# A four-layer graph network on one core: one opening stage, and the zero fill of a dense matrix spread over the first attention slots

## The chip, the core and the metric

The kernel runs on one core of one Trainium2 chip. The metric is the device time of one execution in microseconds (us); lower is better. The engines are PE (matmul), DVE (vector), ACT (scalar), POOL (GpSimd, which here issues indirect DMAs) and SP (which issues plain DMAs). All DMAs are moved by 16 DMA engines.

## What is computed

3125 nodes with 128 features and E = 53125 edges (src, dst), sorted by dst, one self loop per node. Four residual layers, each closed by a layer norm. Only the first two matter here:

```python
# layer 0: attention over the edges, softmax over the edges that enter one node
h = X @ W_in + b_in
q = (h @ Wq + bq) * 0.25;  k = h @ Wk + bk;  v = h @ Wv + bv      # 8 heads of 16
score = sum_d q[dst] * k[src]                                     # per edge and head
out0 = segment_sum(softmax_by_dst(score) * v[src], dst)
x = layernorm(x + out0)
# layer 1: ten propagation steps
for _ in range(10):
    h = 0.9 * segment_sum(edge_weight * h[src], dst) + 0.1 * x
x = layernorm(x + h)
# layers 2 and 3: a second attention and a tensor product over the same edges
```

## The kernel before

**The order of the work.** `build` (L1580) runs the stages one after the other; a stage ends in a barrier of all engines. They are `prepare` (L94), `attention_tables` (L367), the attention `stream_softmax` (L505), `finish_layer` (L1032) as "fin0", `propagate` (L1173), and then layers 2 and 3, which the change does not touch.

**The dense matrix.** `propagate` works on a dense 3200 x 3200 matrix `d.A` in device memory: 25 blocks of 128 rows of 12.8 KB (1600 KB a block), and 104 further rows (1300 KB, "extra") for sums that cross a border between groups. It has to be zero before edge weights are written into it. Those 26 writes of zeros come from an SBUF tile `zeros` and are the fill: `fill` (L1628 to L1632) and `fill_extra` (L1624 to L1626). ACT issues 4 blocks in `prepare`, SP the other 21 and the extra rows in `attention_tables`, through `beside`: 4 first, 2 after each quad of table rows, the rest at the end. That stage ends with a wait for all 26 (`sp.wait_ge(filled, ...)`).

**`prepare`** loads index arrays (SP), makes constants (POOL), and derives from them on DVE the one-hot offsets, keys, cells and split weights. It writes the arrays `brk` and `key` back to device memory.

**`node_tables`** (L223), called by `attention_tables`, makes q and kv rows for 28 tiles of 128 nodes in 7 quads: DVE copies x into a staging tile, PE transposes, ACT copies, PE multiplies with W_in, ACT adds the bias, PE multiplies with Wq|Wk|Wv, DVE adds the bias (L302), SP stores q and kv rows (L272).

**The attention** handles the edges in 104 slots of 512. For each slot SP loads four windows of q rows (L601) and one broadcast row of keys (L605) into buffers four deep, POOL gathers kv rows (L632, four DMAs, three slots ahead), and PE, ACT and DVE do the rest, software-pipelined over some four slots. On DVE the order of one slot g is a fixed list: product and scores of g+1, message of g, accumulation of g-1, `total_weight` of g+1, `repeated` of g+2 (L741, which waits for key row g+2), the running maxima of g+1. SP's opening is: breaks part 0 (L611), loads of slot 0, breaks part 1 (L611, 3072 KB), loads of slots 1 to 3, and then a loop. ACT waits for both parts of the breaks before its first instruction.

**The scatters.** A "part" is one group of 512 edges whose weights POOL writes into `d.A` with four indirect DMAs (L500, `scatter_half`: two at a time). Of 104 parts, 70 (`BESIDE_GATHERS`) are spread evenly over the attention's slots, 10 (`BESIDE_FINISH`) stand in fin0, the last 24 at the start of `propagate`. There SP loads row block k as soon as the parts that can touch it have landed (L1241); `c.need`, the table it looks in, is made by DVE at the start of the attention (L884 to L889).

Of the kernel before, what the change touches and what calls it, by code (L numbers as in the profile page):

```python
# [24 lines left out]
P = 128  # L25
N = 3125
E = 53125
D = 128
# [15 lines left out]
FIRST_FILLS, QUAD_FILLS = 4, 2  # L44
BESIDE_GATHERS, BESIDE_FINISH = 70, 10
# [48 lines left out]
def prepare(nc, d, c, zeros, fill):  # L94


    with Stage(nc, "prep") as s:
# [16 lines left out]
        loaded, zeroed, made, iotas, ones, chained, brk_ready, key_ready, stored = (  # L114
            s.sem(n) for n in ("loaded", "zeroed", "made", "iotas", "ones", "chained", "brk_ready", "key_ready",
                               "stored"))
        block = s.block()
        LOADS = (16 + S) * 16

        @block.sync  # L120
        def _(sp):
# [12 lines left out]
            sp.dma_start(c.group_bases[:], d.group_bases).then_inc(loaded, 16)  # L134
            sp.wait_ge(zeroed, 2)
            sp.dma_start(d.brk[EP:EP + 1].rearrange("(p r) -> p r", p=1), end[:]).then_inc(stored, 16)
            sp.dma_start(c.x[:], d.x.rearrange("(t p) f -> p t f", p=P)).then_inc(stored, 16)
            sp.wait_ge(brk_ready, 1)
            sp.dma_start(d.brk[0:EP].rearrange("(p c) -> p c", p=P), brk[:]).then_inc(stored, 16)
            sp.wait_ge(key_ready, 1)  # L140
            sp.dma_start(d.key.rearrange("(p c) -> p c", p=P), key[:]).then_inc(stored, 16)
            sp.wait_ge(loaded, LOADS)
            sp.wait_ge(stored, 16 * 4)

        @block.scalar
        def _(act):
            act.wait_ge(zeroed, 2)
            fill(act, 0, FIRST_FILLS)

        @block.gpsimd  # L150
        def _(pool):
# [4 lines left out]
            nc.gpsimd.iota(grow[:], pattern=[[1, NG], [0, G]], base=NC, channel_multiplier=0).then_inc(iotas, 1)  # L156
            nc.gpsimd.iota(c.block_ends[:], pattern=[[P, TN]], base=P, channel_multiplier=0).then_inc(iotas, 1)
            nc.gpsimd.iota(trash_i[:], pattern=[[P, T * S]], base=TRASH, channel_multiplier=1).then_inc(iotas, 1)
# [6 lines left out]
            pool.wait_ge(made, 2)  # L165

        @block.vector
        def _(dve):
            count = [0]

            def chain(*instructions):
                for instruction in instructions:
# [4 lines left out]
            nc.vector.memset(zeros[:], 0.0).then_inc(zeroed, 1)  # L177
            nc.vector.memset(end[:], -MASK).then_inc(zeroed, 1)
            dve.wait_ge(iotas, 5)
            dve.wait_ge(made, 2)  # L180
            by_stream = c.ident[:].rearrange("p (s r) -> p s r", s=S)
            chain(nc.vector.tensor_copy(c.iota[:], iota_i[:]), nc.vector.tensor_copy(c.pid[:], pid_i[:]),
                  nc.vector.tensor_copy(c.trash[:], trash_i[:]),
                  nc.vector.tensor_reduce(c.of_stream[:], by_stream, AX, ALU.add),
                  nc.vector.tensor_reduce(c.fold[:], c.ident[:].rearrange("p (s r) -> p r s", s=S), AX, ALU.add))
            dve.wait_ge(loaded, LOADS)

# [5 lines left out]
            dve.wait_ge(key_ready, 1)  # L193

# [4 lines left out]
                  nc.vector.tensor_tensor(c.cell[:], c.key[:], c.trash[:], ALU.subtract))  # L199
            chain(nc.vector.scalar_tensor_tensor(c.cell[:], row[:], float(NC), c.cell[:], ALU.mult, ALU.add))  # L200
# [4 lines left out]
                  nc.vector.tensor_copy(first_base[:], by_slot[:, 0:1]), nc.vector.tensor_copy(cross_f[:], c.crossing[:]))  # L205
# [9 lines left out]
            chain(*[nc.vector.tensor_scalar(tile, tile, 1.0, MASK, ALU.subtract, ALU.mult) for tile in flat[0:2]])  # L215

            for k in range(3):
                chain(nc.vector.tensor_copy(c.w_parts[:, :, k], w[:]))
                if k < 2:
                    chain(nc.vector.tensor_tensor(w[:], w[:], c.w_parts[:, :, k], ALU.subtract))  # L220


def node_tables(nc, c, s, loads, fix, w_row, stores, hidden=None, b_row=None, beside=None,  # L223
                clean=()):
# [37 lines left out]
    def _(sp):  # L262
# [3 lines left out]
        if beside:  # L266
            beside(sp, "first")

        def store(q, i, b):
            sp.wait_ge(rows_ready, q * Q + 2 * Q)  # L270
            for table, a, z in stores:
                sp.dma_start(table[bass.ds(q * (Q * P), Q * P), :].rearrange("(t p) f -> p t f", p=P),  # L272
                             rows[b][:, :, a:z]).then_inc(stored[b], 16)
            if beside:
                beside(sp, "rows", q)
# [4 lines left out]
        if beside:  # L280
            beside(sp, "last")

    @block.vector
    def _(dve):
# [10 lines left out]
        def out(q, i, b):  # L295
            dve.wait_ge(stored[b], (i + 1) * (16 * len(stores)))
            for t in tiles:
                dve.wait_ge(multiplied, q * Q + (t + 1))
                if b_row is None:
                    nc.vector.tensor_copy(rows[b][:, t, :], p_rows[t][:]).then_inc(rows_ready, 1)  # L300
                else:
                    nc.vector.tensor_tensor(rows[b][:, t, :], p_rows[t][:], b_row[:],  # L302
                                            ALU.add).then_inc(rows_ready, 1)
# [61 lines left out]


def attention_tables(nc, d, c, fill, fill_extra, filled):  # L367

    with Stage(nc, "qkv") as s:
        w_in = s.sb("w_in", [P, D])  # L370
        b_in = s.sb("b_in", [P, 1])
        w_qkv = s.sb("w_qkv", [P, 3 * D])
        b_qkv = s.sb("b_qkv", [P, 3 * D])
        loads = [(w_in[:], d.W_in), (b_in[:], d.b_in.rearrange("(p o) -> p o", o=1))]
        for n, (w, b) in enumerate(((d.Wq, d.bq), (d.Wk, d.bk), (d.Wv, d.bv))):
            loads += [(w_qkv[:, n * D:(n + 1) * D], w), (b_qkv[:, n * D:(n + 1) * D], bc(b, 0, P))]

        def finish(chain):

            chain(nc.vector.tensor_scalar(w_qkv[:, 0:D], w_qkv[:, 0:D], 0.25, None, ALU.mult))  # L380
            chain(nc.vector.tensor_scalar(b_qkv[:, 0:D], b_qkv[:, 0:D], 0.25, None, ALU.mult))

        def beside(sp, when, quad=None):

            if when == "first":
                fill(sp, FIRST_FILLS, FIRST_FILLS)
            elif when == "rows":
                fill(sp, quad * QUAD_FILLS + 2 * FIRST_FILLS, QUAD_FILLS)
            else:
                done = 2 * FIRST_FILLS + QUAD_FILLS * (TX // 4)  # L390
                fill(sp, done, TN - done)
                fill_extra(sp)
                sp.wait_ge(filled, 16 * (TN + 1))

        node_tables(nc, c, s, loads, Fix(lambda chain: None, finish), w_qkv,
                    [(d.q_rows, 0, D), (d.kv_rows, D, 3 * D)], (w_in, b_in), b_qkv, beside,
                    [c.acc[:], c.den[:]])
# [91 lines left out]

def scatter_half(pool, d, c, g, half):  # L490
# [14 lines left out]
def stream_softmax(nc, d, c, name, H, window, table, V0, scatter):  # L505
# [6 lines left out]
    with Stage(nc, name) as s:  # L512
# [43 lines left out]
        if scatter:  # L556
# [6 lines left out]
            before = s.sb("before", [1, TN, NG])  # L563
            need_f = s.sb("need_f", [1, TN])
            keyed = [s.sem(f"keyed{b}") for b in ring]
            same_ready, chosen, added, targets, sums, needed = (s.sem(n) for n in (
                "same_ready", "chosen", "added", "targets", "sums", "needed"))
# [27 lines left out]
        def _(sp):  # L595
# [13 lines left out]
            for part, (a, z) in enumerate(((0, EARLY * P + 1), (EARLY * P + 1, T * P + 1))):  # L609
# [3 lines left out]
                if part == 0:  # L613
                    load(0, 0)
            for b in ring[1:]:
# [1089 lines left out]
```

## Time and profile before

| | us |
|---|---|
| median of 3 runs (lowest to highest) | 3942.52 (3941.44 to 3942.9) |
| the profiled execution | 3941.83 |
| its span, first to last instruction | 3940.1 |
| mean granted TensorE clock, share of full speed | 0.846 |

Busy shares of the span: PE 79%, DVE 51%, POOL 43%, ACT 29%. These are means over stages with different limits, so the profile is read stage by stage: a row of a table of windows gives, for one stretch, how long each engine was busy, how many instructions it ran, the granted TensorE clock, the share of time the DMA engines were busy and what they moved. A row of a time line gives start, length, engine, line, what is written from what, and in brackets how long the engine had been idle before it and what ended that. A queue's name ends in q: SPq is SP issuing DMAs.

### The profile page before, as it was taken

Reading aid. Unit: us, or ns where it says so; the run is one execution under the profiler, and the core shown is the slowest. Engines: PE = TensorE matmul, PEld = TensorE weight load, DVE = VectorE, ACT = ScalarE, POOL = GpSimd, SP = SyncE. Lnnn points to the kernel's source line nnn. Section 1 sums busy time; section 2 is a strip of 40 time slices with the busy share of each in tenths; the row PEclk is TensorE's granted clock in tenths of the full one; section 3 lists DMA queues with packets and bytes.
Section 4 is the critical chain, followed back from the end, with each engine's and each line's share of the span. In section 5 each row is a group of like instructions: output and inputs, shape, how many; then the busy total and the mean of one; then the engine's idle time right before and its main releaser. Section 6 shows DMA issues by size and latency. Waiting matters only on the chain. (4 is left out here: it accounts for less than half of the span.)

```text
span 3940.1 us, 65834 instructions
## 1 busy us (share of the span) xinstructions
PE 3114.5 (79%) x17457; PEld 2168.0 (55%) x17457; DVE 2016.6 (51%) x6194; ACT 1127.8 (29%) x3700; POOL 1705.5 (43%) x1688
## 2 busy tenths in 40 slices
PE   2177777777758799999999999945777774899987
PEld 1066666666654355555555555524555553888886
DVE  3299999999960000000000000046999985777775
ACT  1043333333320000000000000026888853333332
POOL 1277777777757200000000000016777750777774
PEclk9566666666669899999999999977877777899998
DMA  8944444444308785575567556614333321555453
GB/s 317 303 123 117 117 117 117 117 117 117 112 6 295 220 300 201 208 283 191 202 222 268 191 202 236 250 39 93 75 76 76 76 48 61 149 137 138 137 137 92
DMA packets 279463, 619.26 MB, mean 157 GB/s; under 512 B 111661, under 2 KB 196195, under 8 KB 251024
## 3 DMA queue, kind: packets, MB, share of 16 engines
q1 hardware_dynamic: 198336, 445.31, 33.2%
q0 software_dynamic: 80480, 166.61, 15.8%
q10 hardware_dynamic: 576, 6.55, 0.4%
q8 instruction: 24, 0.39, 0.0%
q14 instruction: 47, 0.39, 0.0%
HBM read 557.59 MB, written 60.70 MB: 157 GB/s over the span
## 5 line engine op out<-in xcount | busy, mean ns | idle before, releaser
L1321 PE MATMUL prop_p_h<-prop_ring,all_acc 128*128 128x448 f32 (+1 forms) x2520 | 952.9, 538 | 4.3 <-DMA prop_ring<-scratch_A 4.3
L1321 PEld LDWEIGHTS prop_p_h<-prop_ring,all_acc 128*128 128x128 f32 x2520 | 475.7, 190 | 462.6 <-issue 456.4
L1370 DVE SCALAR_TENSOR_TENSOR all_acc<-prop_p_h,all_acc 128x448 f32<-128x448 f32 (+1 forms) x70 | 43.5, 622 | 1167.6 <-PE prop_p_h L1321 1162.7
L250 POOL MEMSET all_acc<- 128x13312 f32 (+1 forms) x3 | 28.0, 9342 | 1325.9 <-POOLq L66 1325.9
L1534 PE MATMUL tp_p_sum<-tp_pick,tp_msg 128*128 128x128 f32 x4160 | 492.1, 278 | 70.9 <-DVE tp_msg L1489 70.8
L632 POOL DMA_INDIRECT attn_gat<-scratch_kv_rows,all_index x416 | 416.9, 1002 | 255.6 <-issue 221.9
L1534 PEld LDWEIGHTS tp_p_sum<-tp_pick,tp_msg 128*128 128x128 f32 x4160 | 474.5, 193 | 88.9 <-issue 75.2
L632 POOL DMA_INDIRECT gat_gat<-scratch_xw_rows,all_index x416 | 410.8, 987 | 189.9 <-issue 127.7
L1438 POOL DMA_INDIRECT tp_gat<-scratch_tp_rows,all_index x416 | 420.9, 1012 | 166.2 <-issue 104.5
L500 POOL DMA_INDIRECT scratch_A<-matrix_add,matrix_to x416 | 408.0, 981 | 173.0 <-issue 122.8
L1400 ACT COPY all_acc<-prop_p_t 128x512 f32<-128x512 f32 (+1 forms) x70 | 37.8, 540 | 1345.8 <-PE prop_p_t L1297 1345.8
L1321 PE MATMUL prop_p_h<-prop_kept,all_acc 128*128 128x448 f32 (+1 forms) x560 | 219.7, 545 | 21.4 <-DMA prop_kept<-scratch_A 19.4
L944 PE MATMUL attn_p_exp<-attn_win,attn_pick_t 128*128 128x128 f32 x832 | 208.5, 432 | 3.2 <-ACT attn_pick_t L668 0.8
L741 DVE SCALAR_TENSOR_TENSOR attn_same<-attn_key_row,all_key,attn_earlier 128x128 bf16<-128x128 f32 (+3 forms) x416 | 205.5, 550 | 6.1 <-DMA attn_key_row<-scratch_key 2.8
L944 PEld LDWEIGHTS attn_p_exp<-attn_win,attn_pick_t 128*128 128x128 f32 x832 | 184.8, 327 | 18.9 <-issue 16.7
L1000 PE MATMUL attn_p_sum<-attn_pick,attn_msg 128*128 128x128 f32 x832 | 187.0, 401 | 1.1 <-DVE attn_msg L827 1.1
L1000 PEld LDWEIGHTS attn_p_sum<-attn_pick,attn_msg 128*128 128x128 f32 x832 | 181.0, 319 | 1.5 <-DVE attn_msg L827 1.5
L1321 PEld LDWEIGHTS prop_p_h<-prop_kept,all_acc 128*128 128x128 f32 x560 | 104.2, 192 | 115.4 <-issue 115.4
L1000 PE MATMUL gat_p_sum<-gat_pick,gat_msg 128*128 128x128 f32 x832 | 158.9, 351 | 0.0
L977 PE MATMUL attn_p_den<-all_w_parts,attn_same 128*128 (+1 forms) x1040 | 74.9, 170 | 105.6 <-DVE attn_same L741 105.4
L654 ACT ACTIVATE attn_away<-all_iota,all_back 128x128 f32<-128x128 f32 x416 | 133.1, 397 | 86.4 <-DMA attn_brk<-scratch_brk 86.4
L700 ACT ACTIVATE attn_decay<-attn_step_up 128x1 f32<-128x1 f32 x104 | 21.1, 203 | 476.8 <-DVE attn_step_up L798 476.8
(255 smaller groups left out, 4840.3 us busy)
## 6 DMA issues: line engine op xcount, KB each, us to landing
prop_ring<-scratch_A SPq DMA_DIRECT2D x180, 1600.0 KB, 7.9
scratch_A<-start_zeros SPq DMA_DIRECT2D x21, 1600.0 KB
attn_win<-scratch_q_rows SPq DMA_DIRECT2D x416, 64.0 KB
attn_key_row<-scratch_key SPq DMA_DIRECT2D x104, 256.0 KB
prop_kept<-scratch_A SPq DMA_DIRECT2D x8, 1600.0 KB
attn_gat<-scratch_kv_rows,all_index POOLq DMA_INDIRECT x416
scratch_A<-matrix_add,matrix_to POOLq DMA_INDIRECT x416
gat_gat<-scratch_xw_rows,all_index POOLq DMA_INDIRECT x416
```

The source lines that it names most:

```text
L500: pool.indirect_dma_start(d.A.rearrange("(n o) -> n o", o=1), bass.IndirectOffsetOnAxis(ap=c.to[:, g * G + t:g * G + t + 1], axis=0), c.ad ...
L632: pool.indirect_dma_start(gat[b][:, t, :], None, table, bass.IndirectOffsetOnAxis(ap=c.index[:, ahead * S + t:ahead * S + t + 1], axis=0)) ...
L654: nc.scalar.activation(away[:, t, :], c.iota[:], ACT.Abs, bias=c.back[:, bass.ds(g * S + t, 1)]).then_inc(awayed, 1)
L741: nc.vector.scalar_tensor_tensor(same[t][:], key_row[b][:, 0:(t + 1) * P], c.key[:, bass.ds(g * G + t, 1)], earlier[:, (G - 1 - t) * P:], ...
L944: last = nc.tensor.matmul(p_exp[:, t, :], pick_t[b % 2][:, t, :], win[b][:, t, :], start=True, stop=True)
L977: last = nc.tensor.matmul(p_add[b % 2][:, t, :], same[u][:, t * P:(t + 1) * P], c.w_parts[:, bass.ds((turn * RING + b) * G + u, 1), :], st ...
L1000: nc.tensor.matmul(p_sum[b % 2][:, t, :], msg[b % 2][:, t, :], pick[b][:, t, :], start=True, stop=True)
L1321: last = nc.tensor.matmul(p_chunk[n], h[:, k, :], rows[:, a:z], start=k == 0, stop=ends)
L1370: nc.vector.scalar_tensor_tensor(ht[:, a:z], p_chunk[n], 1.0 - ALPHA, x01[:, a:z], ALU.mult, ALU.add).then_inc(evacuated, 1)
L1400: nc.scalar.copy(h[:, a:z, :], p_t[:, 0:z - a, :]).then_inc(h_ready, 1)
L1438: pool.indirect_dma_start(gat[b][:, t, :], None, d.tp_rows, bass.IndirectOffsetOnAxis(ap=c.index[:, g * G + t:g * G + t + 1], axis=0)).the ...
L1534: last = nc.tensor.matmul(p_sum[b % 2][:, t, :], msg[b % 2][:, t, k, :], pick[b][:, t, :], start=k == 0, stop=k == 4)
```

## The change

1. `prepare` and `attention_tables` become one stage, `begin`. x and the weights come through ACT's queue while SP loads the index arrays; the quads of table rows run on PE and ACT without the staging copy, and DVE does its preparation between the quads. `c.need` is made here too.
2. The fill is cut into 26 units (unit 0 the extra rows, unit n block n-1), all issued by SP. Six lie in `begin`; the other 20 lie in the attention, one behind the loads of each of the first 20 slots. Unit n is issued after unit n-2 has landed.
3. A part's scatters wait on POOL until the blocks that they can touch are zero; in the first 21 slots POOL issues one part per four slots, later more per slot. 66 parts instead of 70 lie beside the gathers, so 28 instead of 24 are left for `propagate`.
4. Breaks part 1 is issued after the loads of slot 2, and ACT waits for a part only before the slot that reads it.

```diff
-FIRST_FILLS, QUAD_FILLS = 4, 2
-BESIDE_GATHERS, BESIDE_FINISH = 70, 10
+FIRST_FILLS, FILLS = 6, TN + 1
+BESIDE_GATHERS, BESIDE_FINISH = 66, 10
...
+def begin(nc, d, c):
...
             sp.wait_ge(zeroed, 2)
...
+            fill_unit(sp, d, c, 0)
+            fill_unit(sp, d, c, 1)
             sp.wait_ge(brk_ready, 1)
...
+            for q in range(QUADS):
+                sp.wait_ge(rows_ready, (q + 1) * Q)
+                for table, a, z in ((d.q_rows, 0, D), (d.kv_rows, D, 3 * D)):
+                    sp.dma_start(table[q * Q * P:(q + 1) * Q * P, :].rearrange("(t p) f -> p t f", p=P),
+                                 rows[q % 2][:, :, a:z]).then_inc(stored[q % 2], 16)
+                if q + 2 < FIRST_FILLS:
+                    fill_unit(sp, d, c, q + 2)
...
+def fill_unit(sp, d, c, n):
+    if n >= 2:
+        sp.wait_ge(c.fill_done[n % 2], 16 * (n // 2))
+        sp.sem_inc(c.filled, 1)
+    if n == 0:
+        sp.dma_start(d.A[NC * NC:TRASH].rearrange("(p r) -> p r", p=NG), c.zeros[0:NG, :]).then_inc(c.fill_done[0], 16)
+    else:
+        rows = d.A[(n - 1) * (P * NC):n * (P * NC)].rearrange("(p r) -> p r", p=P)
+        sp.dma_start(rows, c.zeros[:]).then_inc(c.fill_done[n % 2], 16)
...
+def scattered_by(slot):
+    late = FILLS - FIRST_FILLS + 1
+    if slot <= late:
+        return 2 * ((slot + RING - 1) // RING)
+    begun = 2 * ((late + RING - 1) // RING)
+    return begun + (2 * BESIDE_GATHERS - begun) * (slot - late) // (NG - 1 - late)
...
-            for b in ring[1:]:
-                load(0, b)
-            with sp.Fori(1, NG // RING) as turn:
+            for turn in range(unrolled):
+                for b in ring:
+                    load(turn, b)
+                    if turn * RING + b == 2:
+                        load_breaks(1, EARLY * P + 1, T * P + 1)
+                    if scatter and FIRST_FILLS + turn * RING + b < FILLS:
+                        fill_unit(sp, d, c, FIRST_FILLS + turn * RING + b)
...
-                while scatter and g >= 0 and issued * NG < (g + 1) * 2 * BESIDE_GATHERS:
+                while scatter and issued < scattered_by(g):
                     part, half = issued // 2, issued % 2
                     if half == 0:
+                        pool.wait_ge(c.filled, min(1 + (part + 1) * G, FILLS))
                         pool.wait_ge(targets, part + 1)
```

**SP, opening of the attention.** Names: `attn_win` a window of q rows, `attn_key_row` the keys of a slot, `attn_brk` the breaks, `scratch_A` the dense matrix. Before, from breaks part 0 to the first loads of slot 1:

```order
L611 DMA attn_brk<-scratch_brk 32x1025 x4
...
L601 DMA attn_win<-scratch_q_rows 128x128
L605 DMA attn_key_row<-scratch_key 128x512
L611 DMA attn_brk<-scratch_brk 32x12288 x4
L481 TENSOR_LOAD all_stream_bases
L482 ISA
```

Now, from the same place to the first loads of slot 3:

```order
L707 DMA attn_brk<-scratch_brk 32x1025 x4
...
L697 DMA attn_win<-scratch_q_rows 128x128
L701 DMA attn_key_row<-scratch_key 128x512
L350 DMA scratch_A<-fill_zeros 128x3200
...
L701 DMA attn_key_row<-scratch_key 128x512
L707 DMA attn_brk<-scratch_brk 32x12288 x4
L350 DMA scratch_A<-fill_zeros 128x3200
L567 TENSOR_LOAD all_stream_bases
L568 ISA
```

The windows and the key row of slots 0, 1 and 2 now each have a fill of 1600 KB behind them; the large breaks part moved from behind slot 0 to behind slot 2, and one fill stands between it and the loads of slot 3. This goes on with one fill per slot up to slot 19.

**POOL, from the first gathers of the attention.** `attn_gat` is a slot's gather, `scratch_A` a scatter. Before:

```order
L632 DMA attn_gat<-scratch_kv_rows,all_index 128x256 x16
L500 DMA scratch_A<-matrix_add,matrix_to 10626048x1 x4
L632 DMA attn_gat<-scratch_kv_rows,all_index 128x256 x4
L500 DMA scratch_A<-matrix_add,matrix_to 10626048x1 x2
L632 DMA attn_gat<-scratch_kv_rows,all_index 128x256 x4
```

Now:

```order
L738 DMA attn_gat<-scratch_kv_rows,all_index 128x256 x20
L598 DMA scratch_A<-matrix_add,matrix_to 10626048x1 x4
L738 DMA attn_gat<-scratch_kv_rows,all_index 128x256 x16
L598 DMA scratch_A<-matrix_add,matrix_to 10626048x1 x4
L738 DMA attn_gat<-scratch_kv_rows,all_index 128x256 x16
```

In the first 21 slots four scatters stand behind 16 gathers, where two or four stood behind 4; after them two or four stand behind each 4, a little more often four than before. At the start of `propagate` 112 scatters stand in a row, where it was 96.

**DVE, in the opening stage.** `begin_rows` is a quad's table rows; the others are the preparation. Now:

```order
L275 TENSOR_TENSOR begin_rows<-begin_p_rows,begin_b_qkv 128x384 x4
L328 CAST all_w_parts<-begin_w 128x416
L330 TENSOR_TENSOR begin_w<-begin_w,all_w_parts 128x416
...
L275 TENSOR_TENSOR begin_rows<-begin_p_rows,begin_b_qkv 128x384 x4
L332 TENSOR_TENSOR begin_below<-begin_group_bases,begin_block_ends 1x2600
L275 TENSOR_TENSOR begin_rows<-begin_p_rows,begin_b_qkv 128x384 x4
L334 TENSOR_REDUCE begin_need_f<-begin_below 1x25
L335 CAST all_need<-begin_need_f 1x25
```

The preparation, which stood in a stage of its own ahead of the quads, now stands between them, and the table of needs behind the last two.

## Rows read from the trace of the kernel before

**Rows 1.** Windows: length; busy of PE, PEld, DVE, ACT, POOL; clock, DMA share, GB/s.

```profile
0.00:157.40 157.40, 33.67 (x98) 16.70 (x98) 38.92 (x74) 12.32 (x17) 17.28 (x15) 0.83 0.87 336
157.40:190.60 33.20, 3.28 (x23) 2.88 (x23) 9.56 (x21) 4.67 (x13) 16.93 (x16) 0.50 0.92 216
190.60:1130.80 940.20, 700.70 (x4474) 577.51 (x4472) 869.18 (x2820) 355.24 (x1132) 676.10 (x680) 0.65 0.40 112
```

**Rows 2.** Windows of the opening stages.

```profile
100.00:120.00 20.00, 4.37 (x8) 2.00 (x8) 3.05 (x7) 0.00 (x0) 0.00 (x0) 0.60 1.02 400
120.00:140.00 20.00, 0.00 (x0) 0.00 (x0) 0.00 (x0) 0.00 (x0) 0.00 (x0) 0.50 1.01 411
```

**Rows 3.** SP queue's waits, 0 to 260 us: total, times, longest.

```profile
SPq L63 <- DMA scratch_A<-start_zeros: 22.0, 1, 22.0
```

**Rows 4.** Time line of SP, from the last fill to slot 2's key row.

```profile
132.83 1.27 SPq L1626 DMA_DIRECT2D scratch_A<-start_zeros  x1
157.38 1.72 SPq L611 DMA_DIRECT2D attn_brk<-scratch_brk  x4
...
162.46 2.55 SPq L611 DMA_DIRECT2D attn_brk<-scratch_brk  x4
...
168.77 10.10 SPq L601 DMA_DIRECT2D attn_win<-scratch_q_rows  x4
178.91 3.17 SPq L605 DMA_DIRECT2D attn_key_row<-scratch_key  x1
```

**Rows 5.** Time line of DVE in the opening stages and at the attention's start.

```profile
29.26 0.59 DVE L188 TENSOR_TENSOR prep_cross<-prep_prv,prep_cur 128x416 f32<-128x416 int32 x1 [24.03 <-DMA all_group_bases<-in_group_bases]
...
61.65 2.49 DVE L302 TENSOR_TENSOR qkv_rows<-qkv_p_rows,qkv_b_qkv 128x384 f32<-128x384 f32 x4 [5.17 <-PE qkv_p_rows L351]
...
161.49 2.85 DVE L887 TENSOR_REDUCE attn_need_f<-attn_before 1x25 f32<-1x2600 f32 x1
...
190.57 0.69 DVE L765 TENSOR_TENSOR attn_prod<-attn_p_exp,attn_gat 128x512 f32<-128x512 f32 x1 [20.60 <-PE attn_p_exp L944]
...
206.68 0.35 DVE L741 SCALAR_TENSOR_TENSOR attn_same<-attn_key_row,all_key,attn_earlier 128x128 bf16<-128x128 f32 x1
```

**Rows 6.** Window 20 to 40 us, where DVE runs most of the preparation.

```profile
20.00:40.00 20.00, 0.00 (x0) 0.00 (x0) 10.19 (x29) 0.00 (x0) 0.00 (x0) 1.00 0.66 224
```

**Rows 7.** First instruction of ACT in the attention.

```profile
184.47 1.28 ACT L654 ACTIVATE attn_away<-all_iota,all_back 128x128 f32<-128x128 f32 x4 [86.41 <-DMA attn_brk<-scratch_brk]
```

**Rows 8.** Windows: attention's start, its steady part, first propagation step.

```profile
160.00:180.00 20.00, 0.00 (x0) 0.00 (x0) 7.01 (x13) 0.00 (x0) 15.50 (x15) 0.50 0.96 205
600.00:800.00 200.00, 150.70 (x958) 124.46 (x956) 185.89 (x603) 76.44 (x243) 148.96 (x150) 0.66 0.41 116
1240.00:1260.00 20.00, 20.00 (x55) 10.22 (x54) 0.00 (x0) 0.00 (x0) 15.21 (x16) 1.00 0.91 313
...
1320.00:1340.00 20.00, 13.74 (x42) 6.31 (x40) 0.00 (x0) 0.00 (x0) 1.97 (x2) 0.99 0.94 221
```

**Rows 9.** Attention messages, one per slot: ns min/median/max, first and last start.

```profile
L827 DVE TENSOR_TENSOR attn_msg<-attn_gat,attn_p_back x104: 671/687/690, 197.4 to 1116.6; 128x512 f32<-128x512 f32 x104
```

**Rows 10.** Waits from 600 to 800 us: POOL's and DVE's.

```profile
POOL attn_gat L632 <- issue: 25.3, 83, 0.3
...
POOL attn_gat L632 <- DVE attn_msg L827: 8.7, 7, 1.5
```

**Rows 11.** The page's groups of gathers and scatters: count | busy, mean ns.

```profile
L632 POOL DMA_INDIRECT attn_gat<-scratch_kv_rows,all_index x416 | 416.9, 1002 | 255.6 <-issue 221.9
...
L500 POOL DMA_INDIRECT scratch_A<-matrix_add,matrix_to x416 | 408.0, 981 | 173.0 <-issue 122.8
```

**Rows 12.** Scatters in `propagate`, 1186 to 1310 us: first and last start.

```profile
L500 POOL DMA_INDIRECT scratch_A<-matrix_add,matrix_to x96: 965/969/979, 1186.7 to 1307.7; - x96
```

**Rows 13.** Time line of PE at the end of the first propagation step.

```profile
1341.08 1.82 PE L1348 MATMUL prop_p_t<-prop_ring,all_same_row 104*104 104x448 f32 x2 [4.96 <-DMA prop_ring<-scratch_A]
```

More of the change, by code:

```diff
@@ L91, in bc @@
     return ap.unsqueeze(axis).to_broadcast(shape[:axis] + [n] + shape[axis:])
[L94 to L97 removed]
+def begin(nc, d, c):
+    with Stage(nc, "begin") as s:
         names = ("cur", "prv", "src", "src_t", "dst_t", "before_t", "to_node", "from_node", "after", "grow", "trash_i")
@@ L220, in _, with node_tables @@
                     chain(nc.vector.tensor_tensor(w[:], w[:], c.w_parts[:, :, k], ALU.subtract))
-def node_tables(nc, c, s, loads, fix, w_row, stores, hidden=None, b_row=None, beside=None,
-                clean=()):
+            out(5)
+            chain(nc.vector.tensor_tensor(below[:], bc(group_bases[:], 1, TN), bc(block_ends[:], 2, NG), ALU.is_lt))
+            out(6)
+            chain(nc.vector.tensor_reduce(need_f[:], below[:], AX, ALU.add))
+            chain(nc.vector.tensor_copy(c.need[:], need_f[:]))
+def fill_unit(sp, d, c, n):
[7 more added lines that the diff above has]
+        sp.dma_start(rows, c.zeros[:]).then_inc(c.fill_done[n % 2], 16)
+def node_tables(nc, c, s, loads, fix, w_row, stores, hidden=None, clean=()):
     width, Q = w_row.shape[1], 4
@@ L298, in out @@
                 dve.wait_ge(multiplied, q * Q + (t + 1))
[L299 to L303, printed above, removed]
+                nc.vector.tensor_copy(rows[b][:, t, :], p_rows[t][:]).then_inc(rows_ready, 1)
         def quad(q, i, b):
@@ L364, in __init__ @@
         self.clear, self.finish = clear, finish
[L367 to L397, printed above, removed]
 def gat_tables(nc, d, c):
@@ L722, in slot @@
                         stage(*later(turn, b, k))
-            for part in two:
-                act.wait_ge(brk_in[part], S * 16)
             pipeline(act, slot, 3)
@@ L898, in chain @@
                 dve.wait_ge(chained, count[0])
-            if scatter:
-                dve.wait_ge(needed, 3)
             dve.wait_ge(topped, NG)
@@ L1618, in build @@
         c.trash = s.sb("trash", [P, T * S])
-        def start():
-            with Stage(nc, "start") as first:
-                zeros = first.sb("zeros", [P, NC])
-                filled = first.sem("filled")
-                def fill_extra(engine):
-                    rows = d.A[NC * NC:TRASH].rearrange("(p r) -> p r", p=NG)
-                    engine.dma_start(rows, zeros[0:NG, :]).then_inc(filled, 16)
-                def fill(engine, block, count):
-                    for k in range(count):
-                        rows = d.A[bass.ds((block + k) * (P * NC), P * NC)].rearrange("(p r) -> p r", p=P)
-                        engine.dma_start(rows, zeros[:]).then_inc(filled, 16)
-                prepare(nc, d, c, zeros, fill)
-                attention_tables(nc, d, c, fill, fill_extra, filled)
-        start()
         with Stage(nc, "matrix") as matrix:
@@ L1641, in build @@
             c.landed = matrix.sem("landed")
-            stream_softmax(nc, d, c, "attn", 8, d.q_rows, d.kv_rows, D, True)
+            c.fill_done = [matrix.sem(f"fill_done{b}") for b in range(2)]
+            c.filled = matrix.sem("filled")
+            with Stage(nc, "fill") as filling:
+                c.zeros = filling.sb("zeros", [P, NC])
+                begin(nc, d, c)
+                stream_softmax(nc, d, c, "attn", 8, d.q_rows, d.kv_rows, D, True)
             finish_layer(nc, d, c, "fin0", copies=S, divide=(0.0, 8, "(d h)"),
```

179 lines of the change are left out of this document (131 added, 48 removed).

## The prediction

> **What bounds the kernel now.** I read the stages first. The opening stages take 157.4 us, the DMA engines are busy 87% of them and PE 33.7 us in all; 33.2 us follow in which the attention fills its pipeline at a DMA share of 0.92; then its slots run at 0.40 [rows 1]. The reader should see two neighbours, one full of DMA and one with room. Within the opening, from 100 to 140 us the DMA share is 1.01 to 1.02 at 400 to 411 GB/s while the engines fall silent [rows 2], and SP then waits 22.0 us for the last fill and nothing else [rows 3]; the attention's first DMA goes out at 157.38 [rows 4]. So the opening is as long as its 41 MB of zeros. The attention's first 33 us are bounded by the breaks: ACT does nothing until 184.47, when the large part has landed [rows 7]. In the steady slots DVE is the bound: 185.9 of 200 us busy [rows 8], one message every (1116.6 - 197.4)/103 = 8.92 us [rows 9]. POOL is close behind: it waited for DVE only 8.7 us in 200, about 0.39 a slot [rows 10].
>
> **The opening without its fills.** The loads are 4.74 MB: eleven index arrays of 208 KB, x with 1792, seven weight and bias tiles of 64, and small ones. At the stage's mean 336 GB/s [rows 1] they need 14 us; before, beside ACT's four fills, DVE had the last of them at 29.26 [rows 5]. ACT's fills are gone, SP still issues its twenty loads one by one: I take 20, between the two ends. From there two chains run side by side.
> DVE: seven quads at 2.49 [rows 5] are 17.4, the preparation 10.2 (29 instructions, the busy time from 20 to 40 us) [rows 6], the table of needs two instructions of 2.85 [rows 5] and a cast, 6.1; with some 5 us for the lead that PE needs ahead of the first quad and for handing p_rows to and fro, 38.7, which ends at 59.
> DMA: fills 0 to 5 (1300 + 5 x 1600 KB), breaks and keys (312 KB), seven quads of 768 KB are 15.3 MB; at 400 GB/s [rows 2] 38 us, which ends at 58. The staging copy and DVE's chains cost nothing more, as these two hide one another.
> The last stores must land, and the stage must close: the last quad stands behind the one before, 1.6 MB or 4 us, then 3 for landing and barrier, an estimate. The attention starts at 66 instead of 157.4: **-91.4**. Ends: 60 (loads after 14) and 75 (loads after 29.3).
>
> **The attention's start.** ACT now starts at once, since it waits only for the 64 KB parts. But DVE's order puts `repeated` of slot 3 into slot 1, and it needs key row 3. Before, that instruction ran at 206.68 [rows 5], 49.3 after the stage began, on DVE's own chain. Now key row 3 stands in SP's queue behind three fills, the large breaks part and three slots' loads. Before, the breaks landed 27.1 us after the stage began (157.38 to 184.47), with two slots' loads and most of the 16 first gathers beside them; and the queue behind them was held: the next windows took 10.10 us to issue and their key row 3.17 [rows 4]. I add three fills of 1.64 MB at 400 GB/s, 12.3; two more slots' loads, 0.5 MB each at the 205 GB/s of that stretch [rows 8], 5.1; and 2 for landing: 47 after the start. So the quick start of ACT is taken back by key row 3, and the gain is 49.3 - 47: **-2.3**. Ends: the 12.6 MB that go before at 400 GB/s with the first 5 us of issue, 36; at 205 GB/s, 61.
>
> **Fills beside the slots.** From slot 4 on, each slot moves 256 KB of windows, 256 of keys, 512 of gathers and a fill of 1600: 2.69 MB. To keep 8.92 us it needs 301 GB/s. The nearest row is the first propagation step, where 1600 KB transfers also run beside POOL's indirect DMAs: 313 GB/s at a share of 0.91 [rows 8]. The shares say the same: 0.41 in the slots, and a fill of 4.1 us adds 0.46, 0.87 in all. A load is issued four slots ahead and a gather three, so a delay of one fill is covered: **0**. The cover is gone if the rate falls under 301; at the lowest saturated row, 205 [rows 8], a slot would take 13.1 us and 17 slots lose 71. Both ends are kept.
> The scatter waits cost nothing either: part p, issued at POOL's slot 4p+1, needs 4p+5 units, and SP confirms those at its slot 4p, which runs up to four slots ahead. If SP fell behind by those slots, the gathers queued behind the wait on POOL would be late next, and DVE's products with them.
> The Trainium skill ("DMA: Bandwidth & Descriptors", Issuing engines are not separate DMA queues) says that DMAs of SP, ACT and POOL all run on the same 16 engines and interleave. By that rule taken alone, moving 20 fills to another stage moves their 82 us along, and the sum below would be 3946. The row with 0.41 speaks for room instead.
>
> **Slots after the fills.** POOL issues 132 halves in the attention instead of 140, but only 12 of them in the first 21 slots; then 1.46 halves a slot instead of 1.35. A gather costs 1.002 busy [rows 11] and 0.30 of issue [rows 10], a scatter 0.981 and 0.30. A slot's 4 gathers and 2.69 scatters were 8.66 us; with 2.93 scatters they are 8.96. That is 0.04 over DVE's pace, over 82 slots **+3**. Ends: 0, and +29 (the 0.39 of waiting turns out to be needed: 9.27 a slot).
>
> **The first propagation step.** Four more parts are 16 scatters. 96 took (1307.7 - 1186.7)/95 = 1.274 each [rows 12], so the last is issued 20.4 us later. PE began the border sums at 1341.08, after a wait for the extra rows [rows 13], 33.4 after the last scatter was issued, so this chain sets the end of the step. Behind the last scatters come block 23, the tail, the extra rows and POOL's two gathers, 5.1 MB. At that stretch's 221 GB/s [rows 8] they need 23 us, and 3 to land: 26 of the 33.4 are needed, 7.4 can be saved, since block 22 will be in by then: **+13**. Ends: +3 (at 313 GB/s) and +20.4 (nothing saved).
>
> **The sum.** -91.4 - 2.3 + 0 + 3 + 13 = -77.7. The profiled execution took 3941.83, 0.7 under the median of the runs: **3864**. About 0.2% or 8 us is what a measurement of this kernel can tell from no change.
>
> **Rivals.**
> 1. *The start is quick* (0.13). If key row 3 is not held, DVE goes by its own chain, with its first product 13 us after the start at the latest (6.1 from ACT's first instruction, as before, 184.47 to 190.57 [rows 5, 7], and slot 0's gathers, four at 1.3 and their landing), and `repeated` of slot 3 another 16.1 later, as before [rows 5]. For: only 27.1 us were needed before with the breaks ahead. Against: the held queue [rows 4]. That is 29 after the start, 18 earlier: 3846.
> 2. *Fills stretch the slots* (0.12). For: 205 to 221 GB/s in two stretches that mix kinds of transfers [rows 8], and 216 in the pipeline's filling [rows 1]. At the middle between 216 and 313, 264 GB/s, a slot takes 10.2 and 17 slots cost 21: 3885.
> 3. *POOL becomes the bound* after slot 21 (0.10). For: 8.96 against 8.92. Against: it waits 0.39 a slot now. With the upper end, 26 more: 3890.
> 4. *The fill is moved, not hidden* (0.04). The change then does not do what it says: its 20 fills of 4.1 us, 82 us, come back in the slots, by the shared engines or because POOL's scatter waits hold its gathers: 3864 + 82 = 3946, no difference. It needs a share near 1.0 where 0.40 stands [rows 1]. This is what the Trainium skill's rule above ("DMA: Bandwidth & Descriptors", Issuing engines are not separate DMA queues) would give if it were all.
> 5. *Slower* (0.03): on SP's queue a slot's windows and key row stand behind a fill; if fills drain so slowly that each slot waits for its own loads, the slots go at the queue's pace. It decides at 8.92 + 86/17 = 14.0 us a slot, 192 GB/s, over 17 slots: 3950 and more. The lowest saturated row, 205, is not far off, but it holds the breaks' transfers, which land once.
>
> **The numbers.** Forecast 0.58, rivals as given. Faster: 0.58 + 0.13 + 0.12 + 0.10 = 0.93; same 0.04; slower 0.03. The range takes in the forecast with the ends of opening and propagation, and rivals 1 to 3 at their prices: 3840 to 3890.
>
> **What would show it.** First attention DMA at 60 to 75 us; `repeated` of slot 3 waiting for a DMA of the key row, some 47 later; a DMA share of about 0.87 at 8.9 us a slot until slot 20, and POOL without waits for fills; then 8.9 to 9.0 a slot with hardly a wait of POOL for messages; 112 scatters in `propagate`, its border sums some 13 later after the first scatter than before. I am wrong if slots with fills run at 10 us or more, or if the opening ends behind its fills after 80 us.

## The result, and the profile after

The changed kernel takes 3858.43 us (median of four runs, 3853.44 to 3862.6), the kernel before, with one more run, 3942.71; the ratio is 0.9782, 95% interval 0.9765 to 0.9799. Forecast were 3864 and a range of 3840 to 3890. The profiled execution took 3853.44 (span 3851.7), 5.0 under its median.

Windows of the kernel after, columns as in [rows 1]: the opening, the attention's start up to `repeated` of slot 3, the slots with fills, the rest of the slots.

```profile
0.00:62.60 62.60, 34.12 (x98) 18.60 (x98) 37.52 (x70) 9.69 (x16) 17.15 (x15) 0.92 0.92 321
62.60:114.50 51.90, 16.97 (x100) 13.42 (x101) 19.34 (x66) 13.97 (x41) 27.94 (x28) 0.53 0.95 287
114.50:260.00 145.50, 106.57 (x686) 87.97 (x684) 129.95 (x422) 52.65 (x168) 72.65 (x74) 0.65 0.85 305
260.00:1030.80 770.80, 579.54 (x3675) 477.54 (x3673) 715.28 (x2311) 293.75 (x935) 571.08 (x579) 0.65 0.40 112
```

The opening shrank from the 157.4 us of [rows 1] to 62.6, and a third stretch is there that before had no like: slots at a DMA share of 0.85 instead of 0.40. SP's time line at the attention's start (compare [rows 4]) and DVE's ([rows 5]):

```profile
62.63 2.50 SPq L707 DMA_DIRECT2D attn_brk<-scratch_brk  x4
...
85.75 0.42 SPq L701 DMA_DIRECT2D attn_key_row<-scratch_key  x1
...
87.58 22.13 SPq L697 DMA_DIRECT2D attn_win<-scratch_q_rows  x4
```

```profile
114.52 0.35 DVE L850 SCALAR_TENSOR_TENSOR attn_same<-attn_key_row,all_key,attn_earlier 128x128 bf16<-128x128 f32 x1 [15.31 <-DMA attn_key_row<-scratch_key]
...
148.66 1.12 DVE L954 SCALAR_TENSOR_TENSOR all_acc<-all_acc,attn_back,attn_p_sum 128x128 f32 x4 [0.94 <-issue]
```

Key row 3 was issued at 85.75 and DVE got it at 114.52, 51.9 after the stage began. Behind it the queue was held: the next windows took 22.13 to issue, where it was 10.10 before ([rows 4]). The row at 148.66 shows an idle of 0.94 ahead of an accumulation, with no engine named.

Messages of slots 2 and 16 in the kernel before, then in the changed one. The 14 slots between them took 125.5 us and now take 132.0, that is 8.97 and 9.43 a slot:

```profile
211.94 0.69 DVE L827 TENSOR_TENSOR attn_msg<-attn_gat,attn_p_back 128x512 f32<-128x512 f32 x1
...
337.48 0.67 DVE L827 TENSOR_TENSOR attn_msg<-attn_gat,attn_p_back 128x512 f32<-128x512 f32 x1
```

```profile
119.73 0.68 DVE L936 TENSOR_TENSOR attn_msg<-attn_gat,attn_p_back 128x512 f32<-128x512 f32 x1
...
251.70 0.68 DVE L936 TENSOR_TENSOR attn_msg<-attn_gat,attn_p_back 128x512 f32<-128x512 f32 x1
```

All messages (one per slot, [rows 9]), and PE at the start and end of the first propagation step ([rows 13]):

```profile
L936 DVE TENSOR_TENSOR attn_msg<-attn_gat,attn_p_back x104: 672/687/690, 85.5 to 1030.8; 128x512 f32<-128x512 f32 x104
```

```profile
1100.33 4.67 PE L1436 MATMUL prop_p_h<-all_ident,all_x 128*128 128x128 f32 x25 [25.29 <-PEq L66]
...
1266.82 1.82 PE L1448 MATMUL prop_p_t<-prop_ring,all_same_row 104*104 104x448 f32 x2 [4.68 <-DMA prop_ring<-scratch_A]
```

The lead over the kernel before (how much earlier the same instruction starts in the profiled execution) can be read at each such place. It is 94.75 us at the attention's first DMA, 92.2 at `repeated` of slot 3 and at the message of slot 2, 85.8 at slot 16's message, 85.8 at the last message, 85.7 at the start of `propagate`, 74.3 at its border sums, 71.9 at the end of the ten steps. Then it grows: 78.9 at the second message of layer 2's attention, 83.0 at its last, 88.4 at the end.

So four things took some of the gain back (key row 3 2.6, slots with fills 6.4, border sums 11.4, the rest of the steps 2.3), and layers 2 and 3 added 16.5 that the prediction did not have.

### The profile page after: what moved, and what is told of

Same layout as the page of the kernel before. It is cut to its first block and busy times, and to the rows that moved or that the text cites. A ratio compares the mean times of both kernels' runs of the same rounds, so it can differ in the third digit from the quotient of the medians.

```text
span 3851.7 us, 65740 instructions
## 1 busy us (share of the span) xinstructions
PE 3116.7 (81%) x17457; PEld 2169.2 (56%) x17457; DVE 2009.2 (52%) x6187; ACT 1125.3 (29%) x3699; POOL 1692.4 (44%) x1688
## 5 line engine op out<-in xcount | busy, mean ns | idle before, releaser
L379 POOL MEMSET all_acc<- 128x13312 f32 (+1 forms) x2 | 16.8, 8418 | 1288.5 <-POOLq L66 1288.5
L1421 PEld LDWEIGHTS prop_p_h<-prop_kept,all_acc 128*128 128x128 f32 x560 | 104.8, 193 | 114.5 <-issue 114.5
L1557 ACT ACTIVATE tp_pick<-tp_away 128x512 f32<-128x512 f32 x104 | 65.5, 630 | 318.0 <-PE tp_p_sum L1634 317.8
```

The costliest lines, as they stand in the source:

```text
L1421: last = nc.tensor.matmul(p_chunk[n], h[:, k, :], rows[:, a:z], start=k == 0, stop=ends)
L1557: nc.scalar.activation(pick[b][:], away[:].rearrange("p (t e) -> p t e", t=G), ACT.Relu, scale=-1.0, bias=1.0).then_inc(picked, 1)
```

## The experiments

Eleven kernels ran. Of each the ratio to the kernel before is given with its 95% interval; that of the changed kernel is 0.9782 (0.9765 to 0.9799).

**Layer 2's attention, old order.** It uses the same function, so the change's fourth part is in it too. Edit:

```diff
-                    if turn * RING + b == 2:
+                    if turn * RING + b == (2 if scatter else 0):
                         load_breaks(1, EARLY * P + 1, T * P + 1)
...
+            if not scatter:
+                for part in two:
+                    act.wait_ge(brk_in[part], S * 16)
             pipeline(act, slot, 3)
```

> The changed kernel, but in the second attention (layer 2) the breaks' large part stands behind slot 0's loads again and ACT waits for both parts before its first instruction; the first attention keeps the new order. Theory A: the change's fourth part also worked there and was missed in the prediction. Then ACT's first wait on the breaks in that stage goes from 5.9 us back to about 30, its first message comes about 15 us later after the stage's start than in the changed kernel (22.3), and 7 to 11 us of that last to the end: 3865 to 3870 us. Theory B: the gathers swallow the early start, and the gain seen there was scatter between executions: within 3 us of the changed kernel, 3858.

Measured: 3866.11, ratio 0.9807 (0.9792 to 0.9822). Time line of ACT, its first instruction in layer 2's attention, changed kernel (where only the barrier, PEq L66, holds it) and then this run:

```profile
2582.44 1.28 ACT L761 ACTIVATE gat_away<-all_iota,all_back 128x128 f32<-128x128 f32 x4 [5.86 <-PEq L66]
```

```profile
2612.69 1.28 ACT L761 ACTIVATE gat_away<-all_iota,all_back 128x128 f32<-128x128 f32 x4 [31.62 <-DMA gat_brk<-scratch_brk]
```

The messages there, in the kernel before and then in the same order:

```profile
L827 DVE TENSOR_TENSOR gat_msg<-gat_gat,gat_prob x104: 682/684/693, 2690.8 to 3223.0; 128x512 f32<-128x512 f32 x104
```

```profile
L936 DVE TENSOR_TENSOR gat_msg<-gat_gat,gat_prob x104: 682/684/693, 2604.7 to 3140.0; 128x512 f32<-128x512 f32 x104
```

```profile
L941 DVE TENSOR_TENSOR gat_msg<-gat_gat,gat_prob x104: 682/683/693, 2625.9 to 3153.7; 128x512 f32<-128x512 f32 x104
```

The wait for the breaks is back. The stage began at 2586.91 here and at 2582.42 in the changed kernel, so its last message is 566.8 after its start instead of 557.6 (570.1 before, where the stage began at 2652.89). The medians differ by 7.7, and their intervals just overlap; the length of the stage is clearer, as all ten other runs, with the new order there, have 555.0 to 559.6. Theory A holds: some 9 us.

**The fourth part alone**, put into the kernel before (breaks part 1 behind slot 2's loads, ACT's waits per part):

> The kernel before with the fourth part of the change alone: the breaks' large part behind the loads of slot 2, ACT waiting for a part only before the slot that reads it, in both attentions. Theory A: without the three fills (4.9 MB, 12 us at 400 GB/s) ahead of it, key row 3 lands some 12 us earlier after the stage's start than in the changed kernel, so the DVE instruction repeated of slot 3 starts 40 us after it (before: 49.3, changed: 51.9), and the second attention gains 7 to 11: 3942.5 - 9 - 9 = 3924, with 3918 to 3930. Theory B: key row 3 is held by the breaks just as long as ACT was, and nothing lasts in the second attention: 3938 to 3942.

Measured: 3926.70, ratio 0.9958 (0.9943 to 0.9973). `repeated` of slot 3 stood at 200.70, 41.3 after the stage began at 159.44 (49.3 before), and layer 2's last message 559.6 after its stage's start (570.1 before). Theory A holds at both places.

**Fills four slots later.** Edit: unit n goes behind the loads of slot n - 2 instead of n - 6, and POOL's schedule shifts by four slots:

```diff
-                    if scatter and FIRST_FILLS + turn * RING + b < FILLS:
-                        fill_unit(sp, d, c, FIRST_FILLS + turn * RING + b)
+                    unit = FIRST_FILLS + turn * RING + b - LATER
+                    if scatter and FIRST_FILLS <= unit < FILLS:
+                        fill_unit(sp, d, c, unit)
```

> The changed kernel with the twenty fills of the attention four slots later (behind the loads of slots 4 to 23), POOL's scatters shifted alike; the breaks stay behind slot 2. Theory A: the three fills ahead of key row 3 cost their transfer: repeated of slot 3 starts about 40 us after the stage's start instead of 51.9, and about 12 us last: 3844 to 3849. Theory B: it is the large breaks part and the gathers that hold the key row, and the fills only go by beside them: 48 to 52 after the start, and 3855 to 3860. Theory C: the hold moves to the first slots with fills, behind which the gain is lost: early at slot 3, but message 16 no earlier than in the changed kernel (251.7), and 3855 to 3860.

Measured: 3845.64, ratio 0.9757 (0.9743 to 0.9770). The stage began at 66.00, and `repeated` of slot 3 came 42.3 later at 108.31, with 2.72 of waiting for its key row. Theory A holds: three fills ahead of that row cost some 10 us there. The medians differ by 12.8; in the profiled execution, which is 6.0 over its median, the last message came only 5.2 earlier after the start (963.0 instead of 968.2).

**Fills four slots later, and the large breaks part behind slot 4's loads:**

```diff
-                    if turn * RING + b == 2:
+                    if turn * RING + b == (4 if scatter else 2):
```

> As the run with the fills four slots later, and the large breaks part of the first attention behind the loads of slot 4 as well. Theory A: nothing large stands ahead of key row 3 then, DVE goes by its own chain, repeated of slot 3 starts about 29 us after the stage's start (as worked out for a quick start), and 20 to 23 us last: 3834 to 3839. Theory B: the 16 to 20 gathers and four slots' loads alone, about 12 MB in descriptors of 512 bytes to 1 KB, hold it: 38 to 42 after the start, no better than with the fills moved alone. Theory C: breaks and fills then collide in slots 4 to 7 and take the gain back: 3848 or more.

Measured: 3839.62, ratio 0.9739 (0.9725 to 0.9754). The stage began at 66.73; DVE, without a wait:

```profile
95.73 0.35 DVE L852 SCALAR_TENSOR_TENSOR attn_same<-attn_key_row,all_key,attn_earlier 128x128 bf16<-128x128 f32 x1
```

That is 29.0 after the start, the quick start of the first rival. The fourth message stands 48.8 after the start instead of 65.5, the last one 952.4 instead of 968.2. Theory A holds, with 16 to 19 us rather than 20 to 23. The 12 MB of theory B were too many: 20 gathers of 128 KB and four slots' loads of 512 KB are 4.7 MB.

**70 parts beside the gathers** (`BESIDE_GATHERS` 66 to 70):

> The changed kernel with 70 parts of scatters beside the gathers, as before, instead of 66 (24 instead of 28 are left at the start of propagate). In the changed kernel POOL still waits 1.0 us for messages in 200 us of steady slots. Theory A: POOL is at its limit there; a slot's 4 gathers and 3.12 scatters at 1.30 and 1.28 us are 9.20 against 8.97, so 82 slots lose 15 to 19; the border sums come 11 to 13 earlier after the stage's start; together 3862 to 3867. Theory B: the issue times on POOL give way, the slots stay at 8.97, and the 11 to 13 of the propagation remain: 3845 to 3849.

Measured: 3846.22, ratio 0.9762 (0.9747 to 0.9777). From PE's start in `propagate` to the border sums it took 151.5 (1106.18 to 1257.71) instead of 166.5; before it was 155.1. The slots kept their pace up to message 80 (763.9 after the start in the changed kernel, 764.2 here) and only then fell behind, 4.5 us by the last message. So B by the total, but A's arithmetic was not wrong: POOL runs ahead of DVE, and for 60 slots that lead paid. POOL issued the last gather of slot 20 30.4 us before that slot's message, and that of slot 75 16.1 before; in the changed kernel it is 30.7 and 28.8. DVE waited for no gather from 300 to 700 us and 9.0 us for gathers from 700 to 1030.

**DVE's register load earlier.** `find_bases` loads the slot's window bases from SBUF into registers, and the accumulation needs them. Edit:

```diff
-                order = [(1, product), (1, scores), (0, message), (-1, find_bases), (-1, accumulate),
+                order = [(1, product), (1, scores), (-1, find_bases), (0, message), (-1, accumulate),
...
```

> The changed kernel with DVE's register load of a slot's bases (find_bases) one place earlier in its list, ahead of message instead of behind it. Theory A: the idle that the trace books as issue before accumulate (0.43 to 0.94 us a slot beside fills, 0.25 without) is the time that this register load takes to come back; it goes under 0.1, slots with fills go back to about 8.97 from 9.4, the first 20 gain 6; the others gain up to 0.25 a slot, as far as POOL lets them (it has 1.0 us in 200): 3845 to 3852. Theory B: the idle has another cause (PE's sums, the instruction stream): it stays before accumulate, and the time is 3856 to 3861. Theory C: a fixed delay moves with the load to the place before message: no change of the total either.

Measured: 3835.73, ratio 0.9735 (0.9722 to 0.9749). DVE's largest wait from 600 to 800 us (total, times, longest), changed kernel and this run:

```profile
DVE all_acc L954 <- issue: 5.1, 19, 0.3
```

```profile
DVE attn_prod L874 <- DMA attn_gat<-scratch_kv_rows,all_index: 12.2, 8, 2.9
```

The idle before the accumulation is gone; beside the fills 1.9 us of it stand ahead of `message` now. Messages 4 to 20 took 140.4 instead of 150.0, messages 28 to 60 279.8 instead of 287.5: 8.74 a slot, 0.24 less. That pace lasts as long as POOL's lead: from 300 to 500 us DVE waits for no gather, from 500 to 1000 it waits 23.0 us for them, and messages 60 to 100 go at 9.03 a slot, where the changed kernel has 8.99. From there on POOL is the bound. Theory A holds, and gained more than I gave it: the last message came 949.3 after the start instead of 968.2.

**All fills in the opening** (the last 17 behind the quads, none in the attention):

> The changed kernel with all 26 fills in the opening stage (the last 18 behind the quads), none in the attention; so the merged stage without the spread fill. Theory A: the twenty fills cost 4.1 us each there, the attention starts 75 to 82 later; its start is as quick as with the breaks moved alone (message 3 at 55 after the start instead of 65.5) and the slots 4 to 20 take 144 instead of 150: 3858 + 79 - 10 - 6 = 3921, with 3914 to 3928. So moving the fill beside the slots would be worth some 60 and merging the two stages some 10 to 15. Theory B: the opening has room beside its DVE chain, and the fills cost it under 60: 3900 or less.

Measured: 3913.26, ratio 0.9930 (0.9915 to 0.9945). The attention began at 132.87, 70 later, so the twenty fills cost 3.5 us each there (425 GB/s from 80 to 120 us). The fourth message came 59.7 after the start. Merging the stages, with the rest of the change, is worth 28 us; spreading the fill some 55 more.

**Fills read from device memory** instead of the SBUF tile:

```diff
-        sp.dma_start(rows, c.zeros[:]).then_inc(c.fill_done[n % 2], 16)
+        source = c.zeros[:] if n < FIRST_FILLS else d.zero
+        sp.dma_start(rows, source).then_inc(c.fill_done[n % 2], 16)
```

`d.zero` is written once in the opening, from the SBUF tile.

> The changed kernel with the twenty fills of the attention read from a zeroed array in device memory (written once in the opening, 1.6 MB, 4 us) instead of the SBUF tile. Theory A: it is the reading of SBUF by the DMA engines that slows DVE's register load; then the idle before accumulate goes back to 0.25 to 0.3 in slots 4 to 16, and a slot there to 8.97 if the transfers keep up: 3853 to 3860. Theory B: any DMA traffic of this density slows it: idle 0.5 to 0.9 and slots of 9.4 as in the changed kernel: 3858 to 3866. Theory C: reading and writing device memory halves the rate, slots wait for their key rows and windows, 10 us or more: 3875 and up.

Measured: 3860.73, ratio 0.9797 (0.9783 to 0.9812). The register loads themselves stand in the trace; their duration in ns (least/median/most), on DVE's queue. Changed kernel beside fills (120 to 250 us), then in steady slots (600 to 800 us):

```profile
L567 DVEq TENSOR_LOAD <-all_stream_bases x13: 344/947/1058, 128.1 to 242.7; - x13
```

```profile
L567 DVEq TENSOR_LOAD <-all_stream_bases x23: 341/343/351, 602.1 to 799.7; - x23
```

This run, beside fills:

```profile
L569 DVEq TENSOR_LOAD <-all_stream_bases x14: 341/346/369, 127.2 to 243.6; - x14
```

At a DMA share of 1.03 (140 to 200 us), the load is as quick as in steady slots, DVE's idle before accumulations from 110 to 260 us is 3.6 instead of 9.4, and messages 4 to 16 take 9.0 a slot instead of 9.5. Theory A holds: it is the reading of SBUF by the fills. The total does not gain: the attention began only at 67.11, 4.5 later, and `repeated` of slot 3 came 55.1 after that instead of 51.9.

**Three edits together** (fills and breaks later, register load earlier):

> Three edits together on the changed kernel: fills four slots later, the first attention's large breaks part behind slot 4, and DVE's register load ahead of message. If the gains add (about 17 and 18 us): 3821 to 3826. If the earlier start is lost because POOL bounds the slots (it already makes DVE wait 12.2 us for gathers in 200 with the load moved): 3830 to 3836.

Measured: 3832.26, ratio 0.9722 (0.9709 to 0.9735). The second case: gains do not add, POOL takes the difference. From 300 to 1000 us DVE waits 36.4 us for gathers, with the register load alone 23.0. It is the fastest kernel of the study, though not shown faster than the register load alone.

**The same with POOL's parts dealt out anew** (59 by the steady slots, 5 behind the last gathers):

> As the run with both, and POOL's parts dealt out anew: 59 instead of 66 by the steady slots, 5 more behind the last gathers, where POOL is idle in the changed kernel (24.5 us before fin0's first scatter), 64 in all; so 30 instead of 28 are left for propagate. Theory A: POOL bounds the slots at 8.74; with 2.6 scatters a slot it needs 8.53, 80 slots gain some 16, propagate loses 6: some 10 us under the run with both. Theory B: DVE or PE bound at 8.7 as well: 0 to 6 slower than it.

Measured: 3837.67, ratio 0.9732 (0.9719 to 0.9746), by the medians 5 slower than the run with the three edits; the intervals overlap. POOL's scatters from 980 us on, first and last start, the run with the three edits and then this one:

```profile
L599 POOL DMA_INDIRECT scratch_A<-matrix_add,matrix_to x172: 965/969/1151, 980.4 to 1220.6; - x172
```

```profile
L601 POOL DMA_INDIRECT scratch_A<-matrix_add,matrix_to x181: 965/969/1044, 979.6 to 1220.3; - x181
```

And the messages of both:

```profile
L938 DVE TENSOR_TENSOR attn_msg<-attn_gat,attn_p_back x104: 670/686/690, 83.2 to 1009.2; 128x512 f32<-128x512 f32 x104
```

```profile
L940 DVE TENSOR_TENSOR attn_msg<-attn_gat,attn_p_back x104: 671/686/690, 84.7 to 976.8; 128x512 f32<-128x512 f32 x104
```

The last message came 32 us earlier, the last scatter at the same time. POOL has 832 indirect DMAs to issue in attention, fin0 and `propagate` together, and where it issues one behind the other, their order does not change when the last is out. The total lies where theory B had it, but not for its reason: the slots did get faster (messages 28 to 60 at 8.63 a slot, and DVE waits for no gather), so theory A was right about the slots. Neither theory had named the end of POOL's list. The border sums began at 1250.33, 30.0 after the last scatter was issued, and at 1244.68 or 24.1 after it in the run with the three edits; why that tail is longer was not tried.

**Two fills in the opening instead of six:**

> The changed kernel with 2 instead of 6 fills in the opening stage and 24 instead of 20 in the attention. The prediction put the opening's DVE chain at 39 us and its transfers at 38, hiding one another. Theory A: with 6.5 MB or 16 us of transfers less, DVE's chain (need ends at 60.3 in the changed kernel) still sets the end: the attention starts no more than 4 us earlier (58 to 65), four slots more carry a fill (+2), 3855 to 3862. Theory B: the transfers set it, and DVE waits for them through the stores: the attention starts 10 to 16 earlier, 3842 to 3850.

Measured: 3849.31, ratio 0.9760 (0.9745 to 0.9775). The attention began at 55.84, 6.8 earlier: between the theories, with a total that theory B had. In the changed kernel DVE stands still ahead of each of the last three quads: 3.25 us with no engine named, 1.87 and 1.44 for the stores of its rows, 6.6 in all. With two fills none of the three is there. Four fills are 16 us of transfers, and about half of it lay on the path.

## Why the prediction was right or wrong

**The opening (-91.4): right in size, not in its reason.** The attention was to start at 66. In the eight profiled executions that have the changed kernel's opening unedited it starts at 62.6 to 66.7. "The two hide one another" was wrong: with four fills less the stage ends 6.8 earlier. In both runs the attention begins 7.0 after DVE starts its last quad, whose stores must land; with six fills that quad starts at 55.63, with two at 48.86, by the waits ahead of the last three quads, 6.6 in all. So the longest chain goes through both DVE and the transfers. The profiled execution is the quickest of the eight, which is part of its 5 us under the median.

**The attention's start (-2.3): right mechanism, 5 us too short.** `repeated` of slot 3 waited for key row 3, 51.9 after the start instead of 47, so +2.6. The runs with the fills and the breaks moved show the two pieces: 42.3 without the fills, 29.0 without either. Two other runs without fills ahead of that row have 41.3 (the fourth part alone) and 46.0 (all fills in the opening), so the fills' piece is 6 to 11 us, where the prediction had added 12.3. The 29 of the first rival was exact; it needed both out of the way.

**Fills beside the slots (0): the term that was mis-sized within the sum, +6.4.** The transfers did fit: from 60 to 260 us POOL waited for a fill only 0.6 us, SP 14.3 in all. A delay of the loads was indeed covered. What I did not look for is that an instruction of DVE's own queue could get slower: the register load went from 343 to 947 ns, and a slot (2 to 16) from 8.97 to 9.43. It lies behind `message` and ahead of `accumulate`, where nothing covers it. The end at +71 and the rival at 10.2 a slot were not near.

The Trainium skill ("DMA: Bandwidth & Descriptors", Issuing engines are not separate DMA queues) says that DMAs run on the same 16 engines whichever engine starts them. The share of 0.85 agrees: the prediction had added 0.41 and 0.46 to 0.87. But rival 4, in which the fills move their whole time along, does not follow from it: the 55 us between all fills in the opening and the changed kernel show that 0.40 left room for them.

**Slots after the fills (+3): 0.** The lead is 85.8 at slot 16 and at the last message. POOL's 8.96 was about DVE's pace; its waits for messages from 600 to 800 us fell from the 8.7 of [rows 10] to 1.0. At 70 parts POOL fell behind only after 60 slots, so a lead of some slots stands between a POOL that is too slow and DVE.

**The first propagation step (+13): +11.4**, within its ends, and by the mechanism that was named: the border sums begin 24.5 after the last scatter was issued (1242.3 to 1266.82) instead of 33.4, where the prediction had 26. With 70 parts the step went back by 15.0. The lower end of this term was added up wrongly: 5.1 MB at 313 GB/s and 3 to land make +6, not +3; 3864 less 7 or less 10 lies inside the range either way.

**"Layers 2 and 3, which the change does not touch": wrong.** That sentence ahead of the prediction is the step that failed. `stream_softmax` serves layer 2 as well, and the fourth part of the change has no condition on the layer. It is worth some 9 us there, by the run with the old order. So the forecast, 5.6 above the median, was near by misses of opposite sign, which is luck: up to the end of the ten steps the lead is 71.9 where the sum had 77.7, and without layer 2's 9 us the forecast would have been too low by 3 or 4.

**What stays open.** From layer 2's last message to the end of the span the kernel before takes 717.1 and the changed one 711.7. Of the eleven runs ten lie between 710.7 and 716.6 and the one with the old opening at 718.4. What causes the 5 us, and how much of it is scatter between executions, was not tried. Within layer 2's attention the lead grows by 12.5, of which the run with the old order gives back 9.2; the other 3.3 are open too.

## What to carry to other kernels

Before calling a stage untouched, look which other stages call the function that the diff edits. Traffic that is moved beside a busy engine is to be priced on every instruction in the engine's queue, register loads too, not only on the transfers; here moving one such load ahead by one place made the kernel some 0.5% faster. And where one engine has a fixed number of instructions to issue up to a point, ask when the last is out: once it issues them without a pause, dealing them out anew, or speeding up another engine, changes little there. Here the last scatter went out at 1242.3 in the changed kernel, at 1225.3 with the register load moved, and at 1220.6 and 1220.3 in the two runs after that.

## What was not expected of the hardware

DVE's load of four registers from SBUF takes 343 ns in steady slots and 947 ns (median; up to 1058) while the DMA engines read the fill's tile out of SBUF (share 0.85 from 114.5 to 260 us); with the same fills read from device memory, at a share of up to 1.03, it takes 346. SP's loads of the same registers hardly slowed beside the fills (302 ns in median, 780 at most). The Trainium skill ("SBUF — State Buffer", SBUF: two separate sides) says that engine ports and DMA ports are disjoint. The computing instructions of DVE agree with it (the 104 messages all take 672 to 690 ns). The register load is slowed all the same. By which way it reads SBUF, no run here shows.

A load that stands behind large ones can land long after it was issued, and what is issued behind it is held: DVE got key row 3 28.8 us after its issue, and the four windows behind it took 22.13 to issue. With breaks and fills behind slot 4, key row 3 was issued at 81.85 and was there when DVE asked at 95.73, and the four windows behind it took 1.88; there the hold came behind the fills, where four windows took 19.68.
